# Queries and keys of the first attention stacked in two 64-row halves

**Trace summary.** The page is one execution under the profiler, slowest core; times in us unless marked ns, Lnnn a source line. Parts: engine busy times, 40 slices in busy tenths (PEclk is TensorE's granted clock), DMA queues, the critical chain, the costliest instruction groups (busy, mean ns, idle before and its releaser), DMA issues.

```text
span 191.9 us, 2713 instructions; the slowest of 8 cores (184.8 to 191.9 us)
## 1 busy us (share of the span) xinstructions
PE 150.6 (78%) x956; PEld 81.7 (43%) x956; DVE 104.6 (54%) x296; ACT 78.6 (41%) x174; POOL 30.6 (16%) x35
## 2 busy tenths in 40 slices
PE   5000888739799999899979998906999997998974
PEld 1000435514563333434343453301327775994853
DVE  2000698137857686769786944420332686734871
ACT  2000114401117666766666748602741154631920
POOL 8200454960000005600010000000000020001400
PEclk9855599985858999999999999975589999999999
DMA  2006322852050294120313004000000000000001
GB/s 64 23 21 149 118 78 52 163 168 85 13 153 0 84 298 137 27 102 9 123 18 115 0 13 148 32 26 5 0 0 0 3 0 0 0 3 0 2 0 31
DMA packets 8054, 10.86 MB, mean 57 GB/s; under 512 B 2395, under 2 KB 6792, under 8 KB 7913
## 3 DMA queue, kind: packets, MB, share of 16 engines
q1 hardware_dynamic: 7799, 10.32, 18.7%
q10 hardware_dynamic: 242, 0.37, 0.7%
HBM read 8.45 MB, written 2.18 MB: 55 GB/s over the span
## 4 chain that ended last, share of the span: by engine, by line
PE 58%; DMA 19%; DVE 15%; ACT 4%; issue 2%; POOL 0%; DVEq 0%; ACTq 0%
PE banks L691 12%; DMA ctx_wide<-ctxT 10%; PE banks L678 10%; PE banks L662 9%; DMA asked<-negm 6%; DVE mx L1076 4%; PE banks L909 2%; DVE xn L1042 2%; PE banks L602 2%; DMA q_parts<-qp 2%; PE banks L976 2%; PE banks L567 2%; PE banks L847 2%; PE banks L717 2%; DMA asked<-q_parts 1%
## 5 line engine op out<-in xcount | busy, mean ns | idle before, releaser
L1076 DVE TENSOR_REDUCE mx<-banks 128x4 f32<-128x616 f32 x64 | 48.8, 796 | 24.5 <-PE banks L662 24.1
L450 ACT ACTIVATE pt<-banks 128x512 f32<-128x512 f32 x80 | 45.1, 593 | 29.3 <-PE banks L678 29.0
L678 PE MATMUL banks<-asked,keys 128*128 128x512 f16 x80 | 32.1, 409 | 7.4 <-DMA asked<-negm 6.7
L662 PE MATMUL banks<-keys,asked 128*128 128x308 f16 x128 | 29.7, 321 | 6.1 <-DMA asked<-q_parts 3.5
L691 PE MATMUL banks<-pt,v 128*32 128x512 f32 x192 | 27.3, 643 | 0.0
L678 PEld LDWEIGHTS banks<-asked,keys 128*128 128x128 f16 x80 | 8.1, 104 | 29.2 <-ACT pt L450 14.5
L662 PEld LDWEIGHTS banks<-keys,asked 128*128 128x128 f16 x128 | 12.6, 107 | 18.6 <-DVE mx L1076 6.6
L567 PE MATMUL banks<-zeros 128*128 128x512 bf16 x44 | 15.8, 477 | 1.2 <-DVE zeros L1050 1.2
L384 POOL TENSOR_TENSOR rstd<-ve,consts_f 128x2 f32<-128x2 f32 x3 | 2.1, 709 | 91.4 <-DVE ve L1035 91.4
L574 PE MATMUL banks<-ctx_wide,wkv 97*128 97x308 f32 x4 | 2.4, 761 | 15.9 <-DMA ctx_wide<-ctxT 15.9
L1030 DVE BATCH_NORM_STATS2 st<-xs 128x6 f32<-128x128 f32 x22 | 5.0, 281 | 18.1 <-DMA xs<-x 18.0
(11 more groups left out here) (176 smaller groups left out, 215.2 us busy)
## 6 DMA issues: line engine op xcount, KB each, us to landing
w_late_s<-w_late SPq DMA_DIRECT2D x4, 596.0 KB, 3.9
q_parts<-qp SPq DMA_DIRECT2D x12, 128.0 KB, 2.3
asked<-q_parts SPq DMA_DIRECT2D x8, 192.0 KB, 2.9
xr<-xT SPq DMA_DIRECT2D x1, 1024.0 KB, 7.3
xs<-x SPq DMA_DIRECT2D x1, 768.0 KB, 6.7
consts_b<-const_b SPq DMA_DIRECT2D x1, 608.0 KB, 20.2
k_parts<-kp SPq DMA_DIRECT2D x3, 154.0 KB
keys<-k_parts SPq DMA_DIRECT2D x4, 115.5 KB
```

The source lines that it names most:

```text
L450: a.activation(pt0[:, t % PT, :], ps[SCORES[t % 2]], ACT.Exp, scale=SCALE0).then_inc(s["a_exp"], 1)
L662: last = mm(ps[MAXIMA[t % 2] + r][:, 0:2 * NK], qst[:, b, g, i * P:(i + 1) * P], kst[:, B * g + b, r * 2 * NK:(r + 1) * 2 * NK], start=Tru ...
L678: mm(ps[SCORES[t % 2]], kst[:, B * g + b, j * P:(j + 1) * P], qst[:, b, g, :], start=True, stop=True).then_inc(s["a_s"], 1)
L1076: v.reduce_max(mx[:, k % 2, :, m % 2, m // 2].rearrange("p (r a) -> p r a", r=2), banks[:, at:at + 2, 0:2 * NK].rearrange("p r (a k) -> p ...
```

**Starting point.**

| what | us |
|---|---|
| time, median of 3 runs (191.57 to 194.0) | 192.8 |
| span of the profiled execution, slowest core (7) | 191.9 |
| spans of the eight cores in it | 184.8 to 191.9 |
| TensorE busy, core 7 | 150.6 |
| VectorE busy | 104.6 |
| ScalarE busy | 78.6 |
| maxima products L662, 128 of them, busy | 29.7 |
| maxima reductions L1076, 64 of them, busy | 48.8 |
| score products L678, 80 of them, busy | 32.1 |
| load of the constants (608 KB, one transfer) behind the next to last shift store, issue to landing | 20.2 |

**Computes.**

```python
q = (query @ Wq + bq).reshape(B, Nq, 16, 8).transpose(0, 2, 1, 3)
k = (key @ Wk + bk).reshape(B, Nk, 16, 8).transpose(0, 2, 1, 3)
v = (value @ Wv + bv).reshape(B, Nk, 16, 8).transpose(0, 2, 1, 3)
attn = softmax(einsum('bhqd,bhkd->bhqk', q, k) * 8 ** -0.5, axis=-1)
out = einsum('bhqk,bhkd->bhqd', attn, v)
```

**Modification.** The stacked rows lie in two halves, at partitions 0 and 64. Each half has 48 rows of two heads and two rows for the shift. The two products of a maxima tile contract 48 rows of different halves; a score tile contracts the half or halves that its keys need. The stores of queries, ones and shifts are two each, and all of the stacked queries is zeroed by VectorE at the start, where VectorE and GpSimd zeroed 32 rows in two pieces.

```diff
-KR = len(QPART) * GD
-KM = KR + GH
+PAIR = 2 * HR
+PM = PAIR + 2
+
+def pair_rows(pair, rows):
+    return slice(P // 2 * pair, P // 2 * pair + rows)
+
+def mask_rows(pair):
+    return slice(P // 2 * pair + PAIR, P // 2 * pair + PM)
+
+SCORE_ROWS = [pair_rows(0, PM), pair_rows(0, PM), slice(0, P // 2 + PM), pair_rows(1, PM), pair_rows(1, PM)]
...
                 for h in range(2):
                     g = slice(2 * h, 2 * h + 2)
-                    sp.dma_start(qst[0:KR, b, g, :], qd[b, g].rearrange("g a t d n -> (a t d) g n"))\
-                        .then_inc(s[f"q_st{2 * b + h}"], 16)
+                    for pair in range(2):
+                        sp.dma_start(qst[pair_rows(pair, PAIR), b, g, :],
+                                     qd[b, g, 2 * pair:2 * pair + 2].rearrange("g a t d n -> (a t d) g n"))\
+                            .then_inc(s[f"q_st{2 * b + h}"], 16)
...
-            sp.dma_start(kst[KR:KM], kones.bitcast(F16).unsqueeze(1).broadcast_to([GH, B * NG0, CW]))\
-                .then_inc(s["kones_st"], 16)
+            for pair in range(2):
+                ones = kones[2 * pair:2 * pair + 2].bitcast(F16)
+                sp.dma_start(kst[mask_rows(pair)], ones.unsqueeze(1).broadcast_to([2, B * NG0, CW]))\
+                    .then_inc(s["kones_st"], 16)
...
-                sp.dma_start(qst[KR:KM, b, 2 * h:2 * h + 2, :].rearrange("a g (t n) -> a (g t) n", t=QT), negm[:, k % 2, :])\
-                    .then_inc(s["a_ng_st"], 16)
+                for pair in range(2):
+                    half = slice(2 * GH * pair * QT // 2, 2 * GH * (pair + 1) * QT // 2)
+                    sp.dma_start(qst[mask_rows(pair), b, 2 * h:2 * h + 2, :].rearrange("a g (t n) -> a (g t) n", t=QT),
+                                 negm[half, k % 2, :]).then_inc(s["a_ng_st"], 16)
...
-            g.memset(asked[KR:, NG0 * NQ // 2:].bitcast(U32), 0).then_inc(s["qst_zero_late"], 1)
-            pool.wait_ge(s["qst_zero_late"], 1)
...
                 for r in range(2):
-                    last = mm(ps[MAXIMA[t % 2] + r][:, 0:2 * NK], qst[:, b, g, i * P:(i + 1) * P],
-                              kst[:, B * g + b, r * 2 * NK:(r + 1) * 2 * NK], start=True, stop=True)
+                    rows = pair_rows(r, PAIR)
+                    last = mm(ps[MAXIMA[t % 2] + r][:, 0:2 * NK], qst[rows, b, g, i * P:(i + 1) * P],
+                              kst[rows, B * g + b, r * 2 * NK:(r + 1) * 2 * NK], start=True, stop=True)
...
-                mm(ps[SCORES[t % 2]], kst[:, B * g + b, j * P:(j + 1) * P], qst[:, b, g, :],
+                rows = SCORE_ROWS[j]
+                mm(ps[SCORES[t % 2]], kst[rows, B * g + b, j * P:(j + 1) * P], qst[rows, b, g, :],
                    start=True, stop=True).then_inc(s["a_s"], 1)
...
-            v.memset(asked[KR:, 0:NG0 * NQ // 2].bitcast(U32), 0).then_inc(s["qst_zero"], 1)
+            v.memset(asked[:].bitcast(U32), 0).then_inc(s["qst_zero"], 1)
```

More of the change, by code:

```diff
@@ L251, in build @@
             "ld_ctx ld_x0 ld_x ld_xr ld_wkv ld_wf ld_wl ld_wkv1 ld_cf ld_cb ld_be "
-            "zeros kst_zero qst_zero qst_zero_late v0_zero k1_zero ctx_pad pads ln_xnp "
+            "zeros kst_zero qst_zero v0_zero k1_zero ctx_pad pads ln_xnp "
             "k0_ps k0_hi k0_lo k_wr k_st kones_st q0_ps q0_hi q0_lo q_wr "
@@ L288, in stack_queries @@
                 sp.wait_ge(s["q_wr"], 16 * len(QPART) * (b + 1))
+                if b == 0:
+                    sp.wait_ge(s["qst_zero"], 1)
                 for h in range(2):
                     g = slice(2 * h, 2 * h + 2)
-                    sp.dma_start(qst[0:KR, b, g, :], qd[b, g].rearrange("g a t d n -> (a t d) g n"))\
-                        .then_inc(s[f"q_st{2 * b + h}"], 16)
+                    for pair in range(2):
+                        sp.dma_start(qst[pair_rows(pair, PAIR), b, g, :],
+                                     qd[b, g, 2 * pair:2 * pair + 2].rearrange("g a t d n -> (a t d) g n"))\
+                            .then_inc(s[f"q_st{2 * b + h}"], 16)
             def load_queries(b):
@@ L299, in stack_keys @@
             def stack_keys(a):
-                sp.dma_start(kst[HR * a:HR * a + HR, :, a * NK:(a + 1) * NK],
+                first = P // 2 * (a // 2) + HR * (a % 2)
+                sp.dma_start(kst[first:first + HR, :, a * NK:(a + 1) * NK],
                              kd[a].rearrange("t (d g) (b k) -> (t d) (g b) k", g=NG0, b=B)).then_inc(s["k_st"], 16)
@@ L471, in _ @@
                     if k >= 2:
-                        act.wait_ge(s["a_ng_st"], 16 * (k - 1))
+                        act.wait_ge(s["a_ng_st"], 32 * (k - 1))
                     a.activation(negm[:, k % 2, :], ps[MISC][0:QT * 2 * GH, 0:P], ACT.Copy, scale=-1.0)\
@@ L670, in score @@
                 if n == 0:
-                    pe.wait_ge(s["a_ng_st"], 16 * (k + 1))
+                    pe.wait_ge(s["a_ng_st"], 32 * (k + 1))
                 if t >= 2:
@@ L764, in _ @@
             pe.wait_ge(s["k_st"], 16 * GH)
-            pe.wait_ge(s["kones_st"], 16)
+            pe.wait_ge(s["kones_st"], 32)
             pe.wait_ge(s["qst_zero"], 1)
@@ L774, in _ @@
                         if m == 0:
-                            pe.wait_ge(s[f"q_st{k}"], 16)
-                            if k == 2:
-                                pe.wait_ge(s["qst_zero_late"], 1)
+                            pe.wait_ge(s[f"q_st{k}"], 32)
                         maximum(k, m)
```

**Predicted.** The prediction took the end as set through the last shift store, behind the load of the constants. It summed -2.0 - 1.5 + 0.7 + 0.7 = -2.1 us and forecast 190.7 us, range 185.5 to 197.0.

**Effect.** The kernel now needs 5.4% more time.

The changed kernel took 203.88 us (median of five runs, 201.92 to 205.81) against 191.99 us before (191.25 to 194.0). The ratio of the runs that count is 1.0544, 95% interval 1.0439 to 1.0649. Slow runs, in which one die of the chip lags the other or the time lies well above the fastest of the kernel, do not count here, which leaves one to three runs of each kernel but the one before, and the profiled executions of three experiments (the layout alone, the maxima halved, the scores halved) are of such runs.

The account below looks back on a forecast made before the run.

Parts of the forecast that it names:

- A credit of -1.5 us ahead of the scores: Before the scores, at 0.69 clock: a maxima pair takes 0.71 us on the chain, against 0.8 of VectorE's reduction; credited -1.5 us.
- A gain of 2.0 us in five jobs: While scores run: two half products at once save time; 0.4 us a job credited, about five jobs count, -2.0 us.
- 0.7 us for the changes of mode between half and whole array: Turns and middle scores: about seven array changes a job, 0.1 us charged to one or two on the path, +0.7 us.
- the 0.13 us that had been counted: Maxima tiles while scores run: two halves at once can save about 0.13 us a tile, 1.0 us a job.
- ScalarE's share of a job: Job of ten score tiles, about 9.5 us: ScalarE was cited as busy 6.69 us of it.
- The strongest way to the other side: Every mode change empties the array: seven a job over five jobs cost +9.5 us, less the gains about 199 us.
- The second stores, charged with +0.7 us ahead of the first scores: Second store of queries, shifts and ones each, about 0.4 us of issue apiece ahead of the first scores: +0.7 us.
- The larger memset: At the start: the larger memset falls into VectorE's idle time before 20 us; no cost was charged.
- set through the last shift store: Kernel's end: last shift store, waited for 11.59 us from 119.47 us; time saved in the job before only lengthens that wait.

Follow-up runs that it names:

- the layout alone: The changed kernel with its stores, memset and layout, but all products contracting 114 rows: 194.62 us in the run that counts, 197.70 to 198.68 in three others.
- the maxima halved: The changed kernel with scores contracting all 114 rows again and maxima still halves: 196.37 and 196.52 us, ratio to before 1.0168.
- the scores halved: The changed kernel with maxima contracting all 114 rows again and most scores still halves: 204.36 and 204.49 us, ratio to before 1.0582.

**Why the prediction was wrong.**

It had said 190.7 us, a small gain, with a range up to 197.0; the kernel took 203.88 us against 191.99.

**The main cause** is TensorE's granted clock. With products over 48 or 50 of the 128 rows, TensorE stayed at 1.2 GHz in three stretches where it ran at or soon came back to 2.4 GHz before. Ahead of the scores (44 to 56 us) the clock was 0.50 of full speed on seven of eight cores, against 0.64 to 0.92 before, and the first unit started 3.4 us later. The first job took 11.4 us instead of 8.62. The last job, behind the wait for the last shift store, took 8.8 to 10.1 us on five cores instead of 5.75 to 6.7. In the middle, six cores had another drop, and five jobs took up to 52.9 us. That the clock costs this much is shown within the changed kernel: the same instructions of the last job took 5.75 us on the cores at 2.4 GHz and 10.11 us on those at 1.2. That the halved products bring the low clock, and not the new stores and layout, is shown by the kernel with the change's layout and stores but whole-row products: it took 194.6 us at best and 197.7 to 198.7 us in three other runs, all under the quickest run of the change (201.9 us), and in its profile the first unit (59.1 us), the first job (8.63 us) and, on seven of eight cores, the last job (5.75 us) are as before. The mean granted clock of the median core was 0.95 in the quickest run of that kernel (0.93 over all four), 0.94 before and 0.86 with the change. With halves kept in the middle jobs only, the kernel took 194.3 and 196.1 us.

Counted over the cores of six profiled executions without added work: in the stretch with maxima alone, the clock stood at 0.50 throughout on 12 of 16 cores with halved maxima and on none of 32 with whole ones; the last job took over 2 us more than its shortest, 5.75 us, on 10 of 16 cores with halved scores and on 4 of 32 with whole ones. Whole products do not guarantee the clock, but halved ones lose it far more often, and the time is that of the slowest of eight cores. The Trainium skill (TensorE: Matmul & The Clock Gate, section "Part 1: The HAM clock gate") says that the throttled state is the default and that activity releases it. These traces agree so far: the clock is low behind the wait for the last store in every kernel, and comes back later, on more of the cores, where the scores fill half the rows.

**Point by point.**
- A credit of -1.5 us ahead of the scores: this step failed, and it failed first. It took the lower clock there as given and made the pair cheaper at that clock. The clock itself went down with the halves, and the first unit started 3.4 us later instead of 1.5 us earlier. Nor did the sum hold any term for the clock in the first and in the last job, where it cost 2.8 and 3.1 us (medians of the cores).
- A gain of 2.0 us in five jobs, less 0.7 us for the changes of mode between half and whole array, so -1.3 us together: right in sign at full clock and somewhat too large. A maxima tile alone took 0.30 us instead of 0.43, the 0.13 us that had been counted. Five jobs took 48.88 us against 49.81, so -0.9 us with the changes of mode in it, 0.2 us a job. On six cores the drop of the clock took more back than that. (ScalarE's share of a job is 6.68 us in the record, not 6.69; nothing rests on it.)
- The changes of mode exist: a load behind a score over both halves waits until 0.32 us after the score's start. What they cost in the change by themselves was not measured.
- The strongest way to the other side, changes of mode that cost +9.5 us and give 199 us, was right in its direction and 5 us short of the time, but for another reason, so its nearness is luck. When only the scores were halved, so that the mode changed around nearly every maxima tile, five jobs at full clock took 53.5 us against 49.9 with whole rows, 3.7 us more. In the change itself most scores and all maxima share one mode, and no such loss shows at full clock.
- The second stores, charged with +0.7 us ahead of the first scores: about right in size, elsewhere. The first unit was not later for it; with the layout alone, the step with the last shift store took 17.0 us against 16.3 before. The two stores there take 1.28 us to issue where one took 0.64, which is of that size.
- The larger memset was said to fall into idle time: right; with the layout alone, the first unit started at 59.1 us against 59.2 before.
- The end was said to be set through the last shift store: right; the wait for it took 11.20 us, against 11.59.

**Still open.** The fillers, whole-array products of zeros in the first and last job, did not bring the time down (204.2 and 207.1 us): compared with the change alone, the last job was short on six cores instead of three, but the first job took 12.1 us instead of 11.4, and the step to the last job 19.1 us instead of 17.2. Why some cores lose the clock in the middle and others don't was not tried. Nor was it tried what it is about the halved products that keeps the clock low: the fewer rows of each, or that two run side by side. With the scores alone halved, the first unit was late too (62.8 us against 59.2), although the maxima ahead of it were whole; the clock was 0.64 on six cores instead of two from 44 to 56 us, and why is open.

**What to carry to other kernels.**

Halving the rows of a product, so that two run side by side, is worth only what their latency does not hide already: 0.2 us a job here. Before splitting the array, look at the granted clock in the stretches with little other work for TensorE, and compare the clock rows after: a kernel whose time is that of its slowest core pays for every core that comes back late. Keeping the halves to the jobs in which other work runs beside them cut the loss but left no gain here: 194.3 and 196.1 us, against 189.2 to 191.8 before. If halves are used at all, group the products of one mode: at full clock five jobs gained 0.9 us with most of them grouped and lost 0.9 or 3.7 us with the mode changing at every maxima tile.

**What the runs showed of the hardware.**

- Half-row products that keep TensorE recorded as busy for 11.82 of 12 us (44 to 56 us, cores 5 and 7 of the changed kernel) left it at 1.2 GHz all that time; the kernel before was recorded busy for 10.29 of the same 12 us on core 1 and ran at 0.91 of full speed. Here the higher busy share of the record went with the lower clock.
- A score on one half and maxima behind it started 0.01 us apart. Behind a score over both halves, the load of the next half-row product started 0.32 us after the score's start. Where whole and half products alternate at every tile, whole maxima between half scores cost 3.7 us in five jobs at full clock, and half maxima between whole scores 0.9 us.
- Eight cores with the same instructions took 193.0 to 201.5 us in one execution of the changed kernel, and the two at these ends differ mainly in stretches where their clocks differ: the last job took 5.75 us on the one and 10.11 us on the other.
